# Tiles' gated product on GpSimd, the first group's rows stored slot by slot, all statistics ahead of the score blocks

### Which function is being tuned?

```python
xn = layernorm(x)
q, k, v = lowrank(xn, Uq, Vq, bq), lowrank(xn, Uk, Vk, bk), lowrank(xn, Uv, Vv, bv)
attn = softmax(einsum("bqhd,bkhd->bhqk", q, k) / DH ** 0.5) ; a = einsum("bhqk,bkhd->bqhd", attn, v)
xf = layernorm(xn, ln_w, ln_b).reshape(-1, 128)
logits = xf @ router_w ; e = argmax(logits) ; xe = xf * sigmoid(max(logits))
routed = (silu(xe @ gate_w[e]) * (xe @ up_w[e])) @ down_w[e]
shared = (silu(xf @ sh_gate) * (xf @ sh_up)) @ sh_down
out = x + a + xn + routed + shared
```

### Which lines change?

- A tile's gate and up values are no longer multiplied on VectorE out of PSUM. ScalarE takes tanh of the gate half as before and then copies both halves to SBUF (GUR), and GpSimd makes the product in three passes, `hidden`. The factor 0.5 moves into the copy of the tile's output. A tile's down product is done two tile jobs later and not one, the tile jobs start at gap 84 and are 8.2 gaps apart (86 and 8.6), and "gu" needs two gaps (three).
- The first group's parts go to a buffer of their own, `first_scr`, laid out as the six slots of QS and KS; each part is stored into its slots when it is ready, and a head is loaded with one DMA for q and one for k (three each before). The other heads' rows of these chunks are stored after these loads.
- The statistics of chunks 5 to 7 are taken ahead of the loop on VectorE, and not in gap -43. 32 dummy matmul sets and not 24 stand ahead of the first block. One memset moves from GpSimd to VectorE, the first residual sums and normalized rows move to other gaps, and "nm" (the maxima's transposes) is placed two gaps later.
- The last store of the output is cut into two halves on two queues.

```diff
-    NEED = {"tile": 2, "gu": 3, "gate": 3, "up": 2, "down": 2, "out": 2, "rank": 2, "q": 2, "k": 2, "x": 2, "v": 2, "z": 2, "nm": 2}
+    NEED = {"tile": 2, "gu": 2, "gate": 3, "up": 2, "down": 2, "out": 2, "rank": 2, "q": 2, "k": 2, "x": 2, "v": 2, "z": 2, "nm": 2}
...
-        place(BPH * i - 12, "nm", i)
+        place(BPH * i - 10, "nm", i)
...
-    TILE0, TILE_STEP = 86, 8.6
...
+    TILE0, TILE_STEP = 84, 8.2
...
         n = place(TILE0 + int(k * TILE_STEP), "tile", k)
...
+    def calm(n):
+        return n - n % BPH + 8 if 8 < n % BPH < 18 else n
...
-    XN_AT = {AT["x", c] - 8: c for c in range(2, NCH)}
-    RES_AT = {AT["k", c] + 9: c for c in range(2, NCH)}
+    XN_AT = {calm(AT["x", c] - 8) if c > 3 else 4 * c - 20: c for c in range(2, NCH)}
+    RES_AT = {calm(AT["k", c] + 9) if c > 3 else 4 * c + 38: c for c in range(2, NCH)}
...
-    GATHER = AT["tile", NS] + 4
+    GATHER = AT["tile", NS + 1] + 4
...
+    first_scr = nc.dram_tensor("first_scr", [2, NSLOT, HG * DH, S], BF16, kind="Internal").ap()
...
+        THR = sb("THR", [P, I])
+        GUR = sb("GUR", [P, 2 * I])
+        HR = sb("HR", [P, 2, I])
...
+        def store_rows(queue, first, n):
+            queue.dma_start(out_t[:, first:first + n, :], RES[:, first:first + n, :]).then_inc(out_stored, 16)
...
-        RUNS = ((0, 3), (3, 2), (5, 1))
-        N_PRE = 6
+        SLOTS = (((0, 3, 1), (3, 2, 1), (5, 1, 1)), ((0, 2, 3), (1, 2, 3), (2, 1, 1)))
+        N_PRE = 2 * 7
...
+        def store_first(queue, c, k, a):
+            put(queue, c, k, a, *SLOTS[k][a])
+            if k == 1 and a == 0:
+                put(queue, c, k, a, 5, 1, 1)
+        def put(queue, c, k, a, first, n, step):
+            src = PARTS[c][0:HG * DH, k, a, :].unsqueeze(1).to_broadcast([HG * DH, n, CH])
+            dst = first_scr[k, first:first + (n - 1) * step + 1:step, :, c * CH:(c + 1) * CH].rearrange("s r n -> r s n")
+            queue.dma_start(dst, src).then_inc(pre_out, 16)
...
-            T, which = ((QS, Q_PART), (KS, K_PART))[k]
-            for first, n in RUNS:
-                src = split_scr[k, which[first]:which[first] + 1 if k == 0 else which[first] + n, h * DH:(h + 1) * DH, 0:S]
-                if k == 0:
-                    src = src.to_broadcast([n, DH, S])
-                queue.dma_start(T[first * DH:(first + n) * DH, 0, h, :], src).then_inc(head_in[h], 16)
+            queue.dma_start((QS, KS)[k][0:KR, 0, h, :],
+                            first_scr[k, :, h * DH:(h + 1) * DH, :].rearrange("s d t -> d s t")).then_inc(head_in[h], 16)
...
-            def store_parts(c, k, done, parts=slice(0, NPART)):
-                sp.dma_start(split_scr[k, parts, :, c * CH:(c + 1) * CH].rearrange("a p n -> p a n"),
-                             PARTS[c if c < 2 else 0][:, k, parts]).then_inc(done, 16)
...
-            for k in range(2):
-                sp.wait_ge(low_done, k + 1)
-                store_parts(0, k, pre_out)
-            for k in range(2):
-                sp.wait_ge(mid_done, 2 + k + 1)
-                store_parts(1, k, pre_out, slice(0, 2))
-            for k in range(2):
-                sp.wait_ge(low_done, 2 + k + 1)
-                store_parts(1, k, pre_out, slice(2, 3))
+            def store_parts(c, k, done):
+                rows = slice(0 if c >= 2 else HG * DH, D)
+                sp.dma_start(split_scr[k, :, rows, c * CH:(c + 1) * CH].rearrange("a p n -> p a n"),
+                             PARTS[c if c < 2 else 0][rows, k]).then_inc(done, 16)
...
+            for c in range(2):
+                for k in range(2):
+                    sp.wait_ge(high_done, 2 * c + k + 1)
+                    store_first(sp, c, k, 0)
+                for k in range(2):
+                    sp.wait_ge(mid_done, 2 * c + k + 1)
+                    store_first(sp, c, k, 1)
+                for k in range(2 - c):
+                    sp.wait_ge(low_done, 2 * c + k + 1)
+                    store_first(sp, c, k, 2)
             sp.wait_ge(pre_out, 16 * N_PRE)
-            load_head(sp, 0, 1)
-            load_head(sp, 1, 1)
-            for h in range(2, HG):
+            for h in range(HG):
                 load_head(sp, h, 1)
-                load_head(sp, h, 0)
+            for c in range(2):
+                for k in range(2):
+                    store_parts(c, k, rest_out)
...
+                        sp.wait_ge(rest_out, 16 * 4)
...
-                if kind == "tile" and k >= 1:
+                if kind == "tile" and k >= 2:
...
-                    sp.dma_start(slot_y[(k - 1) * P:k * P, :], YS[:, k % 2, :]).then_inc(ys_out[k % 2], 16)
-                    if k + 1 < NS:
-                        load_down(k + 1)
+                    sp.dma_start(slot_y[(k - 2) * P:(k - 1) * P, :], YS[:, k % 2, :]).then_inc(ys_out[k % 2], 16)
+                    if k < NS:
+                        load_down(k)
...
-            for qh in range(2):
-                sp.wait_ge(o_done, NHALF_G - 1 + qh)
-                t = slice((B - 1) * TB + qh * TC, (B - 1) * TB + (qh + 1) * TC)
-                sp.dma_start(out_t[:, t, :], RES[:, t, :]).then_inc(out_stored, 16)
-            sp.wait_ge(out_stored, 16 * (B + 1))
+            sp.wait_ge(o_done, NHALF_G - 1)
+            store_rows(sp, NT - 2 * TC, TC)
+            sp.wait_ge(o_done, NHALF_G)
+            store_rows(sp, NT - TC, TC // 2)
+            sp.wait_ge(out_stored, 16 * (B + 2))
...
+            def hidden(k):
+                pool.wait_ge(misc_read, IX["gu", k] + 1)
+                o.done(nc.gpsimd.tensor_tensor(GUR[:, 0:I], GUR[:, 0:I], GUR[:, I:2 * I], ALU.mult))
+                o.done(nc.gpsimd.tensor_tensor(THR[:, :], THR[:, :], GUR[:, 0:I], ALU.mult))
+                nc.gpsimd.tensor_tensor(HR[:, k % 2, :], GUR[:, 0:I], THR[:, :], ALU.add).then_inc(hr_done, 1)
...
-            nc.gpsimd.memset(ZSRC[:, :], 0.0).then_inc(consts, 1)
-            for c in range(2, NCH):
-                o.done(root(c, 0))
...
-                if n in (-12, -8):
-                    residual((n + 12) // 4)
+                if job(n - 1)[0] == "gu":
+                    hidden(job(n - 1)[1])
+                if n in (2 - LEAD, 4 - LEAD):
+                    residual((n + LEAD) // 2 - 1)
...
+                    o.done(root(c, 0))
                     normalize(c, lambda j: XN[:, c % 2, j, :]).then_inc(xn_done, 1)
...
-                            pool.wait_ge(ys_out[s], 16 * ((NS + s) // 2))
+                            pool.wait_ge(ys_out[s], 16 * ((NS + 1 - s) // 2))
...
             middle(1, 1)
+            act.wait_ge(low_done, 4)
+            store_first(act, 1, 1, 2)
+            normalize_twice(0)
...
                 place_values(c, c).then_inc(v_ev, 1)
-            normalize_twice(0)
             act.wait_ge(pre_out, 16 * N_PRE)
-            for h in range(2):
+            for h in range(HG):
                 load_head(act, h, 0)
...
-                            act.wait_ge(pre_out, 16 * N_PRE)
+                            act.wait_ge(rest_out, 16 * 4)
...
-                    if k >= 1:
-                        if k >= 3:
-                            act.wait_ge(ys_out[k % 2], (k - 1) // 2 * 16)
-                        last = nc.scalar.activation(YS[:, k % 2, :], PS[:, 7, 0:D], ACT.Copy)
+                    if k >= 2:
+                        if k >= 4:
+                            act.wait_ge(ys_out[k % 2], (k // 2 - 1) * 16)
+                        last = nc.scalar.activation(YS[:, k % 2, :], PS[:, 7, 0:D], ACT.Copy, scale=0.5)
...
                 if kind == "gu":
-                    nc.scalar.activation(THR[:, :], PS[:, 7, 0:I], ACT.Tanh, scale=0.5).then_inc(tile_th, 1)
+                    if k:
+                        act.wait_ge(hr_done, k)
+                    nc.scalar.activation(THR[:, :], PS[:, 7, 0:I], ACT.Tanh, scale=0.5)
+                    nc.scalar.activation(GUR[:, :], bank, ACT.Copy).then_inc(misc_read, 1)
...
                 if n == 0:
-                    act.wait_ge(pre_out, 16 * N_PRE)
+                    act.wait_ge(rest_out, 16 * 4)
                     exp(0, 0)
...
+            act.wait_ge(o_done, NHALF_G)
+            store_rows(act, NT - TC // 2, TC // 2)
...
             nc.vector.memset(VST[:, 0], 0.0).then_inc(vst_half, 1)
+            nc.vector.memset(ZSRC[:, :], 0.0).then_inc(vst_half, 1)
...
             moments(2, 3, 4)
+            moments(5, 6, 7)
...
             def read_job(kind, k):
-                if kind == "gu":
-                    dve.wait_ge(tile_th, k + 1)
-                    o.done(nc.vector.scalar_tensor_tensor(HR[:, :], THR[:, :], 1.0, PS[:, 7, 0:I], ALU.add, ALU.mult))
-                    nc.vector.scalar_tensor_tensor(HR[:, :], HR[:, :], 0.5, PS[:, 7, I:2 * I], ALU.mult,
-                                                   ALU.mult).then_inc(misc_read, 1)
...
                 read_job(*job(n - 1))
-                if n == 5 - LEAD:
-                    moments(5, 6, 7)
...
-            keep_busy(24)
+            keep_busy(32)
...
```

(20 more changed lines are left out.)

### What did one profiled run look like?

The page is one execution under the profiler, slowest core; times in us unless marked ns, Lnnn a source line. Parts: engine busy times, 40 slices in busy tenths (PEclk is TensorE's granted clock), DMA queues, the critical chain, the costliest instruction groups (busy, mean ns, idle before and its releaser), DMA issues.

```text
span 643.7 us, 23219 instructions
## 1 busy us (share of the span) xinstructions
PE 560.6 (87%) x10056; PEld 308.3 (48%) x10056; DVE 423.3 (66%) x777; ACT 358.4 (56%) x514; POOL 257.0 (40%) x390
## 2 busy tenths in 40 slices
PE   6489898876888999999999999999999999688694
PEld 2245442331535555655565556566655555244241
DVE  6365898653467577778877777777787886366200
ACT  3431274732255567666667776766566665254454
POOL 5239624568237426222422722532222112534731
PEclk9777997998699799999999999999999999989988
DMA  5421251233303323432342323245432210100411
GB/s 139 136 70 34 59 204 55 72 99 82 80 23 97 96 68 102 121 108 71 103 124 64 113 57 86 57 142 143 126 91 69 64 45 19 33 18 19 114 45 34
DMA packets 62530, 52.80 MB, mean 82 GB/s; under 512 B 9115, under 2 KB 54491, under 8 KB 62427
## 3 DMA queue, kind: packets, MB, share of 16 engines
q1 hardware_dynamic: 58225, 46.61, 25.2%
q0 software_dynamic: 2048, 4.21, 2.2%
q10 hardware_dynamic: 2154, 0.49, 0.4%
HBM read 35.38 MB, written 15.63 MB: 79 GB/s over the span
## 4 chain that ended last, share of the span: by engine, by line
PE 64%; DVE 19%; issue 8%; another core or an unknown queue 4%; ACT 2%; POOL 1%; DMA 1%; SPq 0%; POOLq 0%; DVEq 0%; ACTq 0%
PE PS L960 48%; PE PS L1118 11%; DVE MXP L802 8%; DVE MXP L799 2%; DVE U L908 2%; PE PS L1090 1%; DVE U L907 1%; DVE HID L917 1%; ACT U L662 1%; PE PS L1033 1%; PE PS L1051 1%; PE PS L966 1%; ACT PARTS L679 1%; DVE ST L739 1%
## 5 line engine op out<-in xcount | busy, mean ns | idle before, releaser
L802 DVE TENSOR_REDUCE MXP<-PS 128x1 f32<-128x512 f32 x464 | 307.1, 687 | 145.8 <-PE PS L960 125.7
L662 ACT ACTIVATE U<-PS 128x1024 f32<-128x1024 f32 x256 | 258.4, 1023 | 116.8 <-PE PS L960 105.8
L960 PE MATMUL PS<-KS,QS 96*32 96x512 bf16 x2204 | 222.7, 399 | 37.6 <-DVE MXP L802 20.9
L960 PE MATMUL PS<-QS,KS 99*32 99x512 bf16 x2048 | 164.2, 386 | 11.0 <-issue 5.8
L1118 PE MATMUL PS<-U,VST 128*32 128x256 f32 x2048 | 163.5, 387 | 0.8 <-ACT U L662 0.4
L960 PEld LDWEIGHTS PS<-KS,QS 96*32 96x32 bf16 x2204 | 63.7, 97 | 129.7 <-DVE MXP L802 73.6
L1118 PEld LDWEIGHTS PS<-U,VST 128*32 128x32 f32 x2048 | 70.1, 112 | 44.6 <-issue 9.4
L960 PEld LDWEIGHTS PS<-QS,KS 99*32 99x32 bf16 x2048 | 59.5, 98 | 59.7 <-issue 15.5
L508 POOL TENSOR_TENSOR RES<-RES,U 128x256 f32<-128x256 f32 x16 | 11.8, 737 | 118.0 <-DVE U L933 118.0
L492 POOL TENSOR_TENSOR U<-U,LNR 128x128 f32<-128x128 f32 x39 | 17.8, 457 | 101.9 <-PE PS L960 94.9
L960 PE MATMUL PS<-XFT,SHGU 128*32 128x512 f32 x256 | 35.7, 622 | 10.2 <-issue 6.9
(11 more groups left out here) (135 smaller groups left out, 541.8 us busy)
## 6 DMA issues: line engine op xcount, KB each, us to landing
split_scr<-PARTS SPq DMA_DIRECT2D x14, 384.0 KB, 3.0
QS<-split_scr SPq DMA_DIRECT2D x42, 128.0 KB, 3.0
KS<-split_scr SPq DMA_DIRECT2D x42, 128.0 KB, 3.0
WGU<-in_gate_w_dram SPq DMA_DIRECT2D x39, 128.0 KB, 2.1
WGU<-in_up_w_dram SPq DMA_DIRECT2D x39, 128.0 KB, 2.1
WD<-in_down_w_dram SPq DMA_DIRECT2D x39, 128.0 KB, 2.6
U<-slot_x SPq DMA_DIRECT2D x39, 64.5 KB, 2.3
slot_y<-U SPq DMA_DIRECT2D x39, 64.0 KB, 2.0
```

Of the source, the lines that this page charges most:

```text
L662: nc.scalar.activation(PR[:, (v % 2) * 2 + hp], PS[:, 2 * hp:2 * hp + 2, :], ACT.Exp, scale=SCALE).then_inc(p_done, 1)
L802: nc.vector.tensor_reduce(MXP[:, i % 2, j // 2, j % 2:j % 2 + 1], PS[:, block_bank(m), :], AX.X, ALU.max).then_inc(a_max, 1)
L960: last = mm(dst[cols], lhsT[:, cols], rhs, **flags)
```

### How long did it take before?

| | |
|---|---|
| three runs | 662.35, 660.66, 643.24 us (median 660.66) |
| the profiled execution | 645.44 us, span 643.7 us, mean granted clock 0.944 |
| PE busy | 560.6 us (87%) |
| DVE busy | 423.3 us (66%) |
| ACT busy | 358.4 us (56%) |
| POOL busy | 257.0 us (40%) |

### What was predicted before the run?

The prediction saw two stages that can move, the start before the exponentials near 78 us and a steady state with TensorE busy 95%; 645.4 us less 9, 5 and 1 gave about 630, 8 times in 10 between 617 and 648.

### What happened to the run time?

Change in run time: -1.5%.

Ten runs of the changed kernel took 632.47 to 638.50 us, median 634.92; ten of the kernel before 640.78 to 662.35, median 649.48. The ratio is 0.9847, with a 95% interval of 0.9798 to 0.9895: faster by 1.5% (1.1 to 2.0%), or 9.9 us of the 645.4 us of the execution profiled before. The profiled execution after took 636.49 us. The kernel before took some 645 us beside the changed kernel and 649 to 651 beside the experiments, so a time of an experiment compares with the changed kernel's to within about 1%, and the ratios stand beside them.

The account below looks back on a forecast made before the run.

Parts of the forecast that it names:

- the closer tile jobs: At the end: the gather moves about ten gaps earlier, which together with the halved last store gives 1 us.
- the start: Before the exponentials begin near 78 us: shorter hole, moved statistics and fewer half-clock stretches, together about 9 us gained.
- The wait for the first head: At the start, TensorE's 9.9 us hole while first parts go to memory and return as heads: 2 to 3 us gained.
- The statistics: At the start, VectorE's statistics for chunks 5 to 7 leave the chain between two row maxima: about 3.5 us gained.
- the clock: At the start, fewer stretches at half clock (0.50 from 46 to 52 us before): about 4 us gained.
- The product off VectorE: Steady state: half of TensorE's 11.7 us wait for row maxima goes, some 5 us over all tiles; GpSimd's passes off the path.
- The end: After the steady state: gather about ten gaps earlier and last store halved, 1 us gained; the gather's 8.65 us stall only moved.
- The strongest way to the other side: Whole kernel: start's clock drops stay, ScalarE's copy delays exponentials, gather's stall comes twice; ends at 666 us; slower given 0.07.
- ScalarE's copy: Over 39 tiles, in the way to the other side: the added copy holds back exponentials 0.3 us a tile, 12 us.
- The gather's part: In the way to the other side: the gather's stall, among gaps needing VectorE's maxima, comes twice, another 9 us.

Follow-up runs that it names:

- the tiles' part undone: Changed kernel with the product back on VectorE, the down product one tile job later, tile jobs from gap 86 every 8.6; 627.85 us, ratio 0.9634.

### Why was the prediction right in time and wrong in its terms?

The forecast was 630 us from 15 us of gain. The median is 634.9, the ratio 0.9847: 9.9 us of gain. Direction and range held; the likeliest class did not: faster by over 2% was given 0.66, and 1.5% lies in the class of within 2%, which was given 0.27. That the total came within 5 us is in part luck: two terms were larger than forecast, and the closer tile jobs, whose cost to TensorE and the queues had no term at all, gave most of the surplus back. Below, a unit is one of the 128 units of exponentials, four gaps each.

**The main cause is the start, forecast at 9 us** (its three terms add up to 9.5 to 10.5)**.** The first exponential begins at 65.5 us and not at 78.2, 12.8 us earlier. With the start kept and the tiles' part undone, the kernel took 626.7 us (the runs in the ratio), ratio 0.9634, so the start (with the few GpSimd jobs and the maxima's transposes that moved with it) carries more than the whole measured gain. With the statistics of three chunks put back into the loop, and all else as changed, the ratio was 1.0002: nothing is left.

- *The wait for the first head, forecast to shrink by 2 to 3 us*, shrank from 9.9 to 3.0 us; the first block came 5.4 us earlier. The term was mis-sized because it was thought of as one store and one load of fixed length, with fewer loads as an extra. The stores saved nothing: the first load was issued at 22.86 us before and 23.11 after. The 5.4 us are the loads; the other 1.6 us of the shorter wait are the longer dummy matmuls, which end at 24.33 us and not at 22.74. With each load cut into three by rows TensorE waited 6.5 us, with one load whose outer dimension is the six slots 4.5, with three loads that keep the outer dimension of sixteen 3.4, against 3.0 (2.7 to 3.5 in the six traces with these loads). How a load is spread, more than how many there are, set it. The Trainium skill's page "DMA: Bandwidth & Descriptors", section "Why a DMA increments its semaphore by 16 and not by 1", says that a DMA is split over the largest number of engines up to 16 that divides the outer dimension of both its sides. The traces agree: up to 16 packets of a queue under way at once in the changed kernel, at most 8, where one load may overlap the next, with outer dimensions of six and five.
- *The statistics, 3.5 us, and the clock, 4 us.* The mechanism was right. Put back alone they cost 3.6 us between two row maxima, then the clock was 0.53 (near its 1.2 GHz level) from 39 to 50 us, and the first exponential came 6.3 us later, against 7.5 us of the two terms. In the changed kernel that stretch runs at 1.00. The Trainium skill's page "TensorE: Matmul & The Clock Gate", section "What's actually happening", has the clock halved after TensorE has been idle; this trace agrees: the half clock, from 39.2 to 49.5 us, follows the 2.6 us in which TensorE stood idle behind VectorE's statistics. How long it stays down is not set by the hole alone: behind the wait for the first head it was at half for 3.4 us after 4.5 us of waiting (the load whose outer dimension is six) and for 47.7 us after 3.5, with TensorE busy throughout, in one execution of a kernel that has the changed start and differs in its first tile job alone. So the 6.3 us are one execution's, and a changed start does not keep the clock up in every execution; none of the changed kernel's own ten runs is longer than 638.5 us.

**The product off VectorE, forecast at 5 us,** has its mechanism confirmed, its size too small. At the old spacing of the tile jobs, the kernel took 619.2 us with the product on GpSimd and 626.7 with it on VectorE, 7.5 us. TensorE's waits for row maxima between units 24 and 88 were 7.4 us with it on VectorE and none without; that stretch fell from 252.1 to 242.0 us. GpSimd's passes were 0.73 us each, as forecast, and off the path: no wait of TensorE for them is in the trace.

**The closer tile jobs are the step that failed.** The forecast let the gather move ten gaps earlier, gave that, with the split store, a gain of 1 us, and had no price for what the denser jobs push aside. With the jobs put back to their old places and nothing else, the kernel took 619.2 us, some 16 less, ratio 0.9523 and not 0.9847. Two parts of this loss are separated:

- Near 180 us. With the first tile four gaps earlier, 3.3 us of the first two tiles' rows and 4.3 us of chunk 5's normalized rows stand on GpSimd ahead of chunk 4's parts. SyncE's queue takes the stores of these parts before the negated maxima, TensorE waits 5.8 us, and the clock is at half for 6.8 us. With only the first target moved back two gaps (the first tile then comes at gap 89 and not 85), the stretch from unit 16 to 24 fell from 45.4 to 34.9 us and the ratio to 0.9631 from 0.9847. The forecast called GpSimd off the path; for the product it is, for the parts it was not.
- The middle, units 24 to 88. TensorE is 15.4 us busier there than at the old spacing, and the end gives back 12.6. Moving the shared product's jobs alone towards the end gained nothing that the runs show (638.3 us, ratio 0.9800), so this exchange looks close to neutral; as a new wait and a half clock fell into that run's middle, it is argued more than shown.

Some 8 us of the closer jobs' loss stay open (619.2 against 627.3 us, the middle run of the kernel with only the first tile moved). TensorE idles 7.1 us more in the middle stretch than at the old spacing, 3.8 of it for the negated maxima's transfer, and the clock is at half for 7.8 us of that stretch (never at the old spacing), but no run took these alone away.

**The end, forecast at 1 us.** The split store brought nothing: from the end of the last GpSimd sum to the end of the span it is 5.6 us before (638.1 to 643.7) and after (629.2 to 634.8). That the stalls beside the gather would stay was right: in the chain from 500 us on those of over 2 us take 20.3 us before, of which the forecast read only the one of 8.65, and 15.5 after. What ends them the profile does not name.

**The strongest way to the other side** had three parts, all of which were to be seen in small. The half clock at the start shrank from 24.0 us (25.2 to 38.9 and 45.7 to 56.0) to 3.4 (28.1 to 31.5). ScalarE's copy cost TensorE 0.5 us of waits for exponentials from 200 to 500 us, not 12. The loss by crowding that a run separated came from GpSimd's and SyncE's queues. The gather's part is open: its stalls did come among gaps that need VectorE's maxima, as this way feared. TensorE's waits for maxima from unit 104 to the end are, before and after,

```profile
PE PS L960 <- DVE MXP L802: 2.1, 5, 0.7
PE PS L989 <- DVE MXP L838: 15.0, 10, 5.8
```

Yet that stretch is no longer than before (114.6 against 115.7 us), with fewer jobs in it, and no run moved the gather alone.

Open too: with the tiles' part undone the lead grows from 12.4 us at unit 0 to 22.7 at unit 32. The clock was at half for 30.8 us there before and for 13.7 in that run, but what keeps it up, the start or the jobs that moved with it, was not tried alone.

### What carries over to other kernels?

Where a matmul engine's clock falls after a hole, price the hole with the half-speed stretch behind it, and over several executions: 3.6 us of statistics cost 6.3 us at the first exponential. Before jobs are packed closer in a fixed order, follow every in-order queue that they pass for what stands behind them; four gaps on one tile cost some 10 us through two queues. And look at how a transfer is spread and not only at how many there are: the first block waited 1.6 us longer for a load of the same rows with six in its outer dimension than with sixteen.

### What did the runs show of the hardware?

- A load packet of 2 KB took 0.08 to 0.10 us (median) in both kernels, yet TensorE waited 9.9 us for the first head before and 3.0 after: few packets were under way at once before. The DMA share between 24 and 33 us was 0.28 before and 0.90 after, other stores among them.
- One edit that moves 3.6 us of VectorE's work decided about 10 us in the profiled executions (646.2 against 636.5 us).
- In a single wait of 5.8 us for a small transfer (190.9 to 196.7 us) the clock fell, and it was at half for 6.8 us (195.3 to 202.1 us).
- With the same start, the half clock behind the first head's wait lasted 3.4 us (28.1 to 31.5) in the changed kernel's trace and 47.7 us (30.2 to 77.9) in the one with the first tile moved, where TensorE was busy throughout.
